# A four-stage graph and mixture-of-experts kernel: the attention rounds written out instead of looped, the first graph convolution as (A x) W, and router logits as column-tiled products

## The diff under test

In stage one the first layer is now relu(W1loop^T x^T + W1neigh^T (A x)^T + b1): the product with A comes first, straight from the normalized rows, and the two weight products give columns, so that the relu with its bias is one ScalarE instruction and the transpose of the first layer's result is gone. The second layer keeps its form. The second norm's result (`a_x1n`) is made by VectorE and no more by ScalarE, and it needs no shift from GpSimd. The one-time products that folded b1 into the second layer's bias are gone.

In stage three the loops of all five engine programs become Python loops, so that all 35 rounds are written out. The small instructions that held a wait in the loops (`carry_wait`) are left out. The router's weights are padded with zeros to 32 columns; the logits are four products of 32 columns, one for each 32 partitions of PSUM, which ScalarE copies at the start of the next round and TensorE transposes once. The products that count places stand later in TensorE's program, and ScalarE copies the Laplacian's product before the third head's exponentials and not after them.

```diff
@@ GpSimd, stage one
                 if exists(s2, n2):
-                    scale_and_shift("a2", s2, n2)
+                    inverse_deviation("a2", s2, n2)
                 s1, n1 = group_at(j, s, 3)
                 if exists(s1, n1):
-                    scale_and_shift("a1", s1, n1)
+                    inverse_deviation("a1", s1, n1)
+                    shift_by_mean("a1", s1, n1)
@@ all engines, stage three
-            with pool.Fori(0, AJ - 2) as j:
+            for j in range(1, AJ):
                 for s in range(LANES):
-                    one_round(j + 1, s)
-            for s in range(LANES):
-                one_round(AJ - 1, s)
+                    one_round(j, s)
@@ VectorE, stage one
-                si, ni = group_at(j, s, 0)
-                if exists(si, ni):
-                    dve.wait_ge(*at("a_x_half", si, ni))
-                    dve.wait_ge(*at("a_h1_psum", si, ni))
-                    V.tensor_tensor(squares(wide(si, 11)), squares(loop_bank(si)), over_groups(neg_b1), ALU.max).then_inc(rises("a_h1", si), 1)
...
+                so, no = group_at(j, s, -2)
+                if exists(so, no):
+                    dve.wait_ge(*at("a2_rstd", so, no))
+                    k = of_norm("a2", so)
+                    for b in range(WIDE):
+                        last = V.tensor_scalar(squares(wide(so, 6))[:, b, :], squares(wide(so, 0))[:, b, :], moments[:, k, b, 0:1], rstd[:, k, b:b + 1],
+                                               ALU.subtract, ALU.mult)
+                    last.then_inc(rises("a_x1n", so), 1)
@@ VectorE, stage three (seven such)
-                    carry_wait(1)
@@ ScalarE, stage one
-                    act.wait_ge(*at("a_h1t_psum", si, ni))
-                    A.copy(wide(si, 4), columns_bank).then_inc(rises("a_h1t", si), 1)
+                    act.wait_ge(*at("a_u2_psum", si, ni))
+                    A.copy(wide(si, 6), neigh_bank(si)).then_inc(rises("a_u2", si), 1)
+                su, nu = group_at(j, s, 1)
+                if exists(su, nu):
+                    act.wait_ge(*at("a_h1_psum", su, nu))
+                    A.activation(wide(su, 4), h1_bank, ACT.Relu, bias=col_b[:, 0:1]).then_inc(rises("a_h1", su), 1)
                 so, no = group_at(j, s, -2)
                 if exists(so, no):
-                    normalized("a2", so, no, squares(wide(so, 0)), squares(wide(so, 6)), "a_x1n")
...
+                    act.wait_ge(*at("a_ax_psum", sx, nx))
+                    A.copy(wide(sx, 6), ax_bank).then_inc(rises("a_ax", sx), 1)
@@ ScalarE, stage three
+                if g3:
+                    act.wait_ge(*done("d_logt_psum", s3, n3))
+                    A.copy(logits_t[:], psum[:, 3, P:2 * P]).then_inc(marks("d_logt"), 1)
                 shared_up(0)
...
-                for h in range(HEADS - 1):
+                for h in range(HEADS - 2):
                     exps(h)
                 if g0:
                     act.wait_ge(*done("c_xp_psum", s0, n0))
                     A.copy(lap_x, psum[:, 5, :]).then_inc(marks("c_xp"), 1)
-                exps(HEADS - 1)
+                for h in range(HEADS - 2, HEADS):
+                    exps(h)
@@ TensorE, stage one
-            def neighbours(s, done):
-                T.matmul(loop_bank(s), adj_t[:], wide(s, 6), start=False, stop=True, skip_group_check=True).then_inc(rises(done, s), 1)
...
                 if exists(si, ni):
                     pe.wait_ge(*at("a_h1", si, ni))
-                    if exists(su, nu):
-                        pe.wait_ge(*at("a_xt", su, nu))
-                    transposes(columns_bank, squares(wide(si, 11)), rises("a_h1t_psum", si))
+                    if exists(so, no):
+                        pe.wait_ge(*at("a_h2", so, no))
+                    for b in range(WIDE):
+                        T.matmul(squares(out_bank(si))[:, b, :], squares(wide(si, 4))[:, b, :], W["L0_gnn_w2_loop"][:], start=(b == 0), stop=False,
+                                 skip_group_check=True)
+                        last = T.matmul(squares(neigh_bank(si))[:, b, :], squares(wide(si, 4))[:, b, :], W["L0_gnn_w2_neigh"][:], start=(b == 0),
+                                        stop=True, skip_group_check=True)
+                    last.then_inc(rises("a_u2_psum", si), 1)
                 if exists(su, nu):
-                    pe.wait_ge(*at("a_xt", su, nu))
-                    loop_and_neigh(su, "L0_gnn_w1_loop", "L0_gnn_w1_neigh", "a_u1_psum")
...
-                if exists(si, ni):
-                    pe.wait_ge(*at("a_h1t", si, ni))
-                    loop_and_neigh(si, "L0_gnn_w2_loop", "L0_gnn_w2_neigh", "a_u2_psum")
+                    pe.wait_ge(*at("a_ax", su, nu))
+                    T.matmul(h1_bank, W["L0_gnn_w1_loop"][:], wide(su, 4), start=True, stop=False)
+                    T.matmul(h1_bank, W["L0_gnn_w1_neigh"][:], wide(su, 6), start=False, stop=True).then_inc(rises("a_h1_psum", su), 1)
                 if exists(so, no):
                     pe.wait_ge(*at("a_x1n", so, no))
...
-                if exists(su, nu):
-                    pe.wait_ge(*at("a_u1", su, nu))
-                    neighbours(su, "a_h1_psum")
+                    transposes(x1n_bank, squares(wide(so, 6)), sem("a_x1t_psum", so))
+                if exists(sx, nx):
+                    pe.wait_ge(*at("a_xn", sx, nx))
+                    transposes(columns_bank, squares(wide(sx, 2)), rises("a_xt_psum", sx))
+                    by_square(ax_bank, squares(wide(sx, 2)), adj_t[:]).then_inc(rises("a_ax_psum", sx), 1)
                 if exists(si, ni):
                     pe.wait_ge(*at("a_u2", si, ni))
-                    neighbours(si, "a_h2_psum")
+                    T.matmul(out_bank(si), adj_t[:], wide(si, 6), start=False, stop=True, skip_group_check=True).then_inc(rises("a_h2_psum", si), 1)
@@ TensorE, stage three
                     shared_up(0)
+                    pe.wait_ge(*done("d_logt", s3, n3))
+                    T.transpose(psum[:, 3, 0:P], logits_t[:], ident[:]).then_inc(marks("d_logits_psum"), 1)
                     shared_up(1)
...
-                if g3:
-
-                    pe.wait_ge(*done("d_chosen", s3, n3))
...
                     shared_up(3)
+                if g3:
+
+                    pe.wait_ge(*done("d_chosen", s3, n3))
...
                     for b in range(WIDE):
-                        last = T.matmul(psum[:, 3, b * EXPERTS:(b + 1) * EXPERTS], squares(token_columns)[:, b, :],
-                                        W["L1_ffn_Wr"][:], start=(b == 0), stop=True, skip_group_check=True)
-                    last.then_inc(marks("d_logits_psum"), 1)
+                        last = T.matmul(psum[b * HD:(b + 1) * HD, 3, P:2 * P], W["L1_ffn_Wr"][:], squares(token_columns)[:, b, :],
+                                        start=True, stop=True, skip_group_check=True)
+                    last.then_inc(marks("d_logt_psum"), 1)
```

More of the change, by code:

```diff
@@ L165, in wide, with out_bank @@
             return lane(s, k, 2)
-        def loop_bank(s):
-            return psum[:, s, :]
+        def out_bank(s):
+            return psum[:, s % 2, :]
         def neigh_bank(s):
-            return psum[:, LANES + s % 2, :]
-        columns_bank, out_bank = psum[:, 6, :], psum[:, 7, :]
+            return psum[:, 2 + s % 2, :]
+        ax_bank, h1_bank, columns_bank, x1n_bank = (psum[:, k, :] for k in range(4, 8))
         def group_at(j, s, ahead):
@@ L271, in build @@
         shifts = sb("shifts", [P, 2 * LANES, WIDE])
-        neg_b1, c2, neg_c2, b1_rows = (down_w[:, 1, k, :] for k in range(4))
-        b2_rows, b1_cols, b1_adj = (down_w[:, 2, k, :] for k in range(3))
+        b2_rows, c2, neg_c2 = (down_w[:, 1, k, :] for k in range(3))
         neg_top = sb("neg_top", [P, HEADS, WIDE])
@@ L743, in _ @@
                 wide_group(AJ - 1, s)
-            wide_group(AJ, 0)
+            for s in range(2):
+                wide_group(AJ, s)
             dve.wait_ge(sem("gates_loaded"), 16 * 9)
@@ L822, in router_of @@
             def router_of(s):
-                return [router[:, s % SLOTS, k] for k in range(12)], psum[:, 3, 0:PAIR * EXPERTS].rearrange("p (b e) -> p b e", b=PAIR)
+                return [router[:, s % SLOTS, k] for k in range(12)], psum[:, 3, 0:PAIR * HD].rearrange("p (b e) -> p b e", b=PAIR)[:, :, 0:EXPERTS]
             wide_choice = [P, PAIR, EXPERTS]
@@ L984, in _ @@
                 one_round(0, s)
-            with dve.Fori(0, AJ - 2) as j:
+            for j in range(1, AJ):
                 for s in range(LANES):
-                    one_round(j + 1, s)
-            for s in range(LANES):
-                one_round(AJ - 1, s)
+                    one_round(j, s)
             for s in range(2):
@@ L1255, in _ @@
                 one_round(0, s)
-            with act.Fori(0, AJ - 2) as j:
+            for j in range(1, AJ):
                 for s in range(LANES):
-                    one_round(j + 1, s)
-            for s in range(LANES):
-                one_round(AJ - 1, s)
```

(17 more changed lines are left out.)

106 lines of the change are left out of this document (32 added, 74 removed), and 2 rows, old and new, of the table SHARED.

## What the kernel has to compute

```python
def reference(x, adj, ...):
    ...
        def _graph_conv(x, adj, w_loop, w_neigh, b):
            loop = jnp.einsum('bnd,dh->bnh', x, w_loop)
            neigh = jnp.einsum('nm,bmh->bnh', adj, jnp.einsum('bnd,dh->bnh', x, w_neigh))
            return loop + neigh + b
        h = jax.nn.relu(_graph_conv(x, adj, w1_loop, w1_neigh, b1))
        h = jax.nn.relu(_graph_conv(h, adj, w2_loop, w2_neigh, b2))
        return (x + h) * 0.5
    ...
        shared = gelu(x @ W1s + b1s) @ W2s + b2s
        rw = jax.nn.softmax(x @ Wr, axis=-1)
        topw, topi = jax.lax.top_k(rw, K)
    ...
    x = x + _L0_gnn_ref(_layernorm(x, axis=-1), adj, ...)
    x = x + _L0_ffn_ref(_layernorm(x, axis=-1), ...)
    x = x + _L1_gnn_ref(_layernorm(x, axis=-1), adj, adj, ...)
    x = x + _L1_ffn_ref(_layernorm(x, axis=-1), ...)
    return x
```

## Where the time went without the edit

| | us |
| --- | --- |
| median of 3 runs (lowest to highest) | 2198.4 (2197.7 to 2199.75) |
| the profiled execution: its time | 2199.22 |
| the profiled execution: its span | 2197.5 |
| TensorE busy in the span | 1851.5 (84%) |
| VectorE busy | 1425.9 (65%) |
| ScalarE busy | 1332.0 (61%) |
| GpSimd busy | 1012.2 (46%) |
| stretch 100 to 155 us (stage one): TensorE, VectorE, ScalarE, GpSimd busy | 50.34, 38.51, 44.82, 32.34 |
| stretch 1000 to 1100 us (stage three): TensorE, VectorE, ScalarE, GpSimd busy | 92.06, 80.00, 73.37, 59.64 |

### Profiler output for the unedited kernel

How to read it: one execution, slowest core, us unless ns; L and a number is a source line. 1 busy time by engine, 2 the same in 40 slices (tenths; PEclk the granted TensorE clock), 3 DMA queues, 4 the chain that set the end, 5 groups by cost and what they waited for, 6 DMA issues and landing times.

```text
span 2197.5 us, 47985 instructions
## 1 busy us (share of the span) xinstructions
PE 1851.5 (84%) x14264; PEld 1492.3 (68%) x14264; DVE 1425.9 (65%) x6271; ACT 1332.0 (61%) x3437; POOL 1012.2 (46%) x1534
## 2 busy tenths in 40 slices
PE   5999876676658999989898989999669999999960
PEld 4777644444446776767776767777559999999960
DVE  4666645555547887878787878887635655655536
ACT  3888744444447777767677777777435545545520
POOL 4556411111114655656555656566435555555540
PEclk9999989999969999999999999999879999999985
DMA  2222150000000111111111111111132222222269
GB/s 64 68 67 76 48 134 0 0 0 0 0 1 26 36 38 33 40 38 41 42 40 33 40 32 39 40 40 31 35 94 78 63 74 77 66 71 76 67 257 403
DMA packets 122608, 132.33 MB, mean 60 GB/s; under 512 B 20161, under 2 KB 100417, under 8 KB 118337
## 3 DMA queue, kind: packets, MB, share of 16 engines
q1 hardware_dynamic: 102128, 93.58, 13.8%
q0 software_dynamic: 16896, 35.16, 4.7%
q10 hardware_dynamic: 3408, 1.48, 0.3%
HBM read 67.43 MB, written 62.73 MB: 59 GB/s over the span
## 4 chain that ended last, share of the span: by engine, by line
PE 35%; issue 21%; POOL 20%; DVE 12%; ACT 6%; DMA 2%; POOLq 0%; SPq 0%; DVEq 0%
PE psum L1622 11%; PE psum L1614 11%; POOL routed_rows L560 9%; POOL rstd L551 4%; PE psum L1386 3%; PE psum L1287 3%; DMA room<-routed_out 2%; POOL rstd L495 2%; ACT room L1164 2%; ACT room L1168 2%; DVE room L762 2%; DVE room L760 2%; DVE room L767 2%; POOL room L576 1%; POOL rstd L547 1%
## 5 line engine op out<-in xcount | busy, mean ns | idle before, releaser
L613 POOL DMA_INDIRECT routed_out<-room,row_token x272 | 264.5, 972 | 73.0 <-issue 61.7
L560 POOL DMA_INDIRECT routed_rows<-routed,row_idx x256 | 254.3, 993 | 64.5 <-issue 61.4
L1622 PE MATMUL psum<-room 128*128 128x128 f32 x2176 | 253.9, 275 | 0.0
L1622 PEld LDWEIGHTS psum<-room 128*128 128x128 f32 x2176 | 250.9, 192 | 1.7
L1614 PE MATMUL psum<-room 128*128 128x256 f32 x1088 | 242.1, 381 | 0.0
L1287 PE MATMUL psum<-ident,room 128*128 128x128 f32 x1408 | 199.7, 281 | 48.0 <-ACT room L1116 19.6
L1277 ACT ACTIVATE room<-psum,room 128x256 f32<-128x256 f32 x544 | 228.0, 470 | 17.1 <-PE psum L1614 11.1
L1386 PEld LDWEIGHTS psum<-room,gate_v 128*128 128x128 f32 x768 | 102.6, 202 | 188.8 <-DVE room L767 186.9
L1614 PEld LDWEIGHTS psum<-room 128*128 128x128 f32 x1088 | 205.5, 191 | 26.7
L1287 PEld LDWEIGHTS psum<-ident,room 128*128 128x128 f32 x1408 | 161.8, 144 | 78.5 <-issue 26.7
L502 POOL TENSOR_TENSOR starts<-ones 128x1 f32<-128x1 f32 x100 | 19.9, 199 | 420.8 <-DVE routed L860 243.8
(11 more groups left out here) (244 smaller groups left out, 4517.2 us busy)
## 6 DMA issues: line engine op xcount, KB each, us to landing
routed<-routed_rows SPq DMA_DIRECT2D x136, 132.0 KB, 2.2
room<-routed_out SPq DMA_DIRECT2D x16, 1024.0 KB, 17.2
room<-in_x SPq DMA_DIRECT2D x32, 256.0 KB, 3.0
x_scratch<-room SPq DMA_DIRECT2D x32, 256.0 KB, 3.0
room<-x_scratch SPq DMA_DIRECT2D x32, 256.0 KB, 2.9
y_scratch<-room SPq DMA_DIRECT2D x32, 256.0 KB, 2.3
states<-y_scratch SPq DMA_DIRECT2D x8, 1024.0 KB, 13.6
out<-states SPq DMA_DIRECT2D x8, 1024.0 KB, 15.8
```

Of the source, the lines that this page charges most:

```text
L560: pool.indirect_dma_start(routed_dram, bass.IndirectOffsetOnAxis(ap=row_idx[:, s % SLOTS, b, k:k + 1], axis=0), routed[:, s % SLOTS, b, :] ...
L613: pool.indirect_dma_start(parts_dram, bass.IndirectOffsetOnAxis(ap=row_token[:, s, a:a + 1], axis=0), squares(tile(s, 11))[:, a, :], None) ...
L1622: last = T.matmul(squares(bank(s, 1))[:, a, :], squares(tile(s, 12 + c))[:, a, :], tile(s, 6 + 3 * (a // 2))[:, c * P:(c + 1) * P], start= ...
```

## Timing with the edit

Change in run time: -3.5%.

The kernel after takes 2120.16 us (2119.43 to 2122.64), 0.9645 of the time before (95% interval 0.9629 to 0.9662): 78 us less. Its profiled execution has a span of 2118.3 us beside 2197.5 us.

A forecast was written before the change was run, and what follows sets the result against it. It took stage one as bound by a ring of two rounds and stage three by TensorE, busiest at 92 per cent. Savings of 22 + 20 + 13 + 3 = 58 us from 2198 us gave 2140 us, range 2106 to 2172 us.

The forecast's parts named there:

- the returns: Stage three's loop end: TensorE waits 3.4 us for its own instructions; six passes, about 20 us, returned by written-out rounds.
- the router: Stage three: narrow weights with 128 columns, added transpose and copy come out 0.1 us a round better, 3 us.
- the first stage: Stage one: two rounds lose 1.3 us, plus two small GpSimd instructions; 0.7 us a group, 22 us in all.
- the orders: Stage three: new orders save half of TensorE's waits for the Laplacian product's copy (18.6 us) and the choice (8.3 us), 13 us.
- a ring of two rounds: Stage one: second-layer sum on TensorE, VectorE, GpSimd, ScalarE's normalization, TensorE's transposes of x, sum again; 1.3 us shorter.
- TensorE's part of the ring: Stage one: transposes of x, product with A and one final product remain, 2.2 us instead of 4.6, saving 2.4 us.
- VectorE's added normalization: Stage one: VectorE takes over the second normalization, four instructions of 0.28 us, costing 1.1 us against TensorE's saving.
- The way to the other side: Stage three: straight-line code fetched with stalls, 18 more of 3.4 us, +61 us, giving 2221 us; slower had chance 0.05.
- The rival: Stage three: a stall like the loop's in every written-out round, 20 us not returned, 2221 us; slower had chance 0.05.

## Review

### Why the prediction was right

The forecast was 2140 us (2106 to 2172), faster, as 22 us for stage one, 20 us for the returns of stage three's loop, 13 us for its orders and 3 us for the router: 58 us. Measured were 2120.16 us, 78 us less. The direction and the first stage came as argued; the returns were priced too low, and the orders came out right in sum but not in parts. Between the two profiled spans, stage one gave 22.2 us and stage three's periods (the time from one group's last sum to the next) 46.8 us. The other 10 us lie outside of what the forecast priced: the start 4.7, the recurrence 2.8 and the third stage's first group 4.7 us shorter, the end 2 us longer.

**Main cause.** The largest single part is the loop of the third stage. With that loop alone written out the kernel before went from 2199.5 to 2171.9 us, 27.6 us. Of 31 periods before, five, at the loop's returns, were 32.8 to 34.3 us; nearly all steady ones became 27.96 us, which is 27.3 us from these five and 3.8 us from the others. At each return TensorE's branch itself lasted 3.8 to 4.3 us, where the other engines' branches took less than 0.1 us and TensorE's own in the loop of stage one 0.2 us.

**The term that was mis-sized: the returns.** I took TensorE's idle time at a return, 3.4 us, times six passes, 20 us. There are five returns between six passes, and each cost about 5.5 us (27.3 us for five). TensorE stood 3.1 to 3.6 us at each, 16.9 us in all. What the step left out is the time after the idle: at the return at 947 us TensorE's granted clock was 1.00 before the gap and 0.53 over the 6.6 us behind it, so that the first two products of the shared expert took 3.78 us instead of 1.88 us. Over the five returns the work behind the gap took 1.1 to 2.6 us more than in an ordinary round, 9.0 us in all, and the more the lower the granted clock was (0.76 to 0.53). A further 0.3 us a return was not placed.

**The first stage: right in sum, with some luck.** I saw it as a ring of two rounds: the second-layer sum on TensorE, VectorE, GpSimd, ScalarE's normalization, the transposes of x on TensorE, and a sum again. The rows that I named for it do not show this ring, but the starts and ends in the trace do. 22 us were forecast and the stretch between its first and last sums fell from 228.8 to 206.6 us. TensorE's part of the ring was to go from 4.6 to 2.2 us; it went to 2.7 us on the mean. VectorE's added normalization was sized at 1.1 us; it took 1.1 us in one round and 2.1 to 2.2 us in the next, and VectorE's part grew by 1.4 us on the mean. What made up for both is a term that I had put at nothing: before, TensorE began the transposes of x 0.74 us after ScalarE had x ready, since it still waited for ScalarE's copy of the first layer's result or was at other products, and after, 0.14 us. GpSimd's part fell by 0.2 us. The ring went from 15.0 to 13.7 us, 0.65 us a group where 0.7 us had been forecast. With the normalization back on ScalarE, behind the first one, the stretch took 212.9 us, so 6.3 us belong to the move to VectorE and some 16 us to the rest, the new form of the first layer. For these 16 us the ring is argued from the trace and not isolated: TensorE was busy for 92% of the steady rounds both before and after, and its busy time fell by 0.6 us a group as the ring did.

**The orders: right sum, wrong parts.** I counted half of two waits of TensorE in stage three, for ScalarE's copy of the Laplacian's product and for VectorE's choice of experts, 13 us of 26.9 us. Put back alone, the earlier counting of places lengthens the steady period from 27.40 to 27.82 us, 11.8 us over 28 periods; the later copy of the Laplacian's product changes it by nothing (27.38 us), although TensorE waits 0.57 us for it in each round. That wait lies in TensorE's program ahead of another one, for VectorE's inverse of the sums, which takes up what the first gives back: it was 0.2 to 0.6 us a round before, 0.98 us after, and 0.1 us with the later copy. So half of the two waits was the right sum by luck: one is worth nothing, and the other more than its length. A round goes through VectorE, GpSimd, ScalarE and TensorE in turn, and one segment of it changed much: from the moment when ScalarE has written the columns for the MLP's widening product to VectorE's first maximum of the scores it took 4.58 us before and 4.07 us after. Before, TensorE was still busy with earlier work when those columns were ready; after, it waits 0.20 us for them. With the earlier counting alone put back the segment took 4.50 us again.

**The router: nearly nothing.** 3 us were forecast, from a saving of 0.1 us a round. TensorE's time for it fell more than that, from 0.92 us to 0.46 us a round with the transpose (from the start of the products to that of what follows); yet with the old products put back the steady period rose only from 27.40 to 27.44 us, 1.1 us in all. With the counting of places left at its old point the shorter router even turned into a wait: TensorE stood 0.68 us for the choice there, where it had stood 0.30 us before the change. The Trainium skill, on the page TensorEngine Tiling (Array Packing), section Theoretical Speedup, gives up to a factor of four for a dimension of at most 32. The four tiles here took 0.35 us where the old products took 0.92 us, a factor of 2.6, and the round didn't see it; as weights and moving columns changed places too, this is no clean test of that factor.

**Left out of the forecast.** The small instructions that held waits cost 0.12 us a round (27.52 us with them back), 3.4 us. With them the steps add up: from 27.96 us with the loop alone written out, 0.12 us for these, 0.42 us for the counting of places and 0.04 us for the router lead to 27.38 us, and 27.40 us was measured. The third stage's first group comes 4.7 us earlier after the recurrence; put back alone, the copy's order takes 1.3 us of that back and the small instructions, the router and the counting 0.4 to 0.5 us each, and the rest was not isolated. Another 4.7 us at the start cannot be put to the change, as the first sum's time differs by as much between kernels with the same first stage.

**The way to the other side did not open.** The rival was a stall like the loop's in every written-out round, which would have made 2221 us. With the loops written out no steady period was above 28.2 us, and the page shows 134 packets of instructions where it shows 176 with the loops.

### What to carry to other kernels

Price a loop's return from the distance between equal marks in successive rounds, and not from the idle time of one engine: here 3.4 us of idle on the mean cost 5.5 us, most of the difference because the work behind it ran at a lower granted clock. And look at each loop by itself, at the records of its branches: in stage one, with a fifth of the instructions in the body, TensorE's return took 0.2 us. A wait of the busiest engine is worth its length only if no later wait in the same round takes it up; look for the next wait on that engine before counting it. A saving ahead of a wait for another engine only lengthens that wait, so the order of the work behind it has to move as well.

### What the runs showed of the hardware

In stage one of the kernel after, VectorE's normalization of four 128 x 128 squares, one instruction each, took 2.1 to 2.2 us in all 14 rounds in which GpSimd's addition of 512 columns ran beside it, and 1.1 us in the 18 others. The whole difference lies in one of the four instructions: it took 1.3 to 1.4 us, about as long as the addition (1.3 us), and the other three 0.34 us as ever. VectorE, two successive rounds:

```profile
116.85 1.11 DVE L657 TENSOR_SCALAR room<-room,moments,rstd 128x128 f32<-128x128 f32 x4
...
124.07 2.21 DVE L657 TENSOR_SCALAR room<-room,moments,rstd 128x128 f32<-128x128 f32 x4
```

and GpSimd there:

```profile
117.07 1.01 POOL L494 TENSOR_TENSOR rstd<-rstd,half_neg 128x4 f32<-128x4 f32 x1
...
124.16 1.27 POOL L519 TENSOR_TENSOR room<-room,down_w 128x512 f32<-128x512 f32 x1
```

A power over four columns beside it did not slow it. This was not tried by itself, so that the addition held the instruction up is an inference from their overlap.
